# A four-layer perceiver: self-attention reordered without barriers, cross attention weights in fewer groups

### What is the reference?

```python
# layer 0: ALiBi biases          layer 1: rotary queries and keys, 4 key/value groups
# layer 2: q, k, v = silu(x W); directions q/(|q|+eps), then scaled by |q|, |k| and a scale per head
# layer 3: queries and keys through a latent: k_eff = W_dq.T @ W_uq.T @ W_uk
scores = where(causal, q @ k.T * scale (+ bias), -inf)
x = x + softmax(scores) @ v @ Wo (+ bo)
```

### Which lines change?

In cross attention the weighted values of blocks 0 and 1 follow step 2, those of 2 and 3 step 4; before, one block followed each of the steps 1 to 4. In self-attention each weight has a semaphore of its own and the barriers inside the stage go. Queries are masked block by block as they come; one pair of value copies comes ahead of the first exponentials and the rest behind them; the exponentials of the next group come behind the copies of this one's transposes; the output projection of a group comes behind the weighted values of the next. Rotary tables are multiplied in from PSUM and only the sum stays on GpSimd. For layer 2 the norms are summed by matmuls with tokens on the partitions (32 of 8 columns), root and ratio are taken on 256 elements, and the ratios are spread back with matmuls against the identity; its values are projected in the same function. In layer 3 the projections of x come before the products of the weights.

```diff
-WEIGHTED_AT = {1: (0,), 2: (1,), 3: (2,), 4: (3,)}
+WEIGHTED_AT = {2: (0, 1), 4: (2, 3)}
...
-            sp.dma_start(tile[:], by_rows(dram[name + n])).then_inc(st['weights'], 16)
+            sp.dma_start(tile[:], by_rows(dram[name + n])).then_inc(st['in_' + n], 16)
...
-    nc.all_engine_barrier()
...
         def scores(G):
             if G:
                 pe.wait_ge(*st.at('shifted', 2 * G))
             else:
-                pe.wait_ge(*st.at('q_masked', 4 * C))
+                pe.wait_ge(*st.at('table_parts', len(bias_parts)))
+                pe.wait_ge(*q_done(3))
+                pe.wait_ge(*k_done)
...
         def turn(G, i):
...
-            if G and i < 2:
-                pe.wait_ge(*st.at('x_added', 2 * (G - 1) + i + 1))
+            if G == 0 and i < 2:
+                pe.wait_ge(*st.at('values', 2 * (i + 1)))
+            if G >= 2 and i < 2:
+                pe.wait_ge(*st.at('x_added', 2 * (G - 2) + i + 1))
...
         for G in range(GROUPS):
             if G + 1 < GROUPS:
                 scores(G + 1)
-            if G:
-                out(G - 1)
             for i in range(4):
                 turn(G, i)
                 if i:
                     weighted(G, i - 1)
             weighted(G, 3)
+            if G:
+                out(G - 1)
...
-        for n in range(2):
-            for g in range(C):
+        masks = cst['pairmask'] if q_scale == 1.0 else q_masks
+        for g in range(C):
+            for n in range(2):
+                a.wait_ge(*q_done(2 * g + n))
                 for h in range(2):
                     a.activation(qm[:, g, 8 * n:8 * n + 8, h, :], qt[:, g, n * 512:(n + 1) * 512].rearrange("p (b s) -> p b s", s=S),
...
+        if L != 2:
+            values_out(0)
         exponentials(0)
+        if L != 2:
+            for n in range(1, T // 2):
+                values_out(n)
         for G in range(GROUPS):
-            if G + 1 < GROUPS:
-                exponentials(G + 1)
             for i in range(4):
...
                 a.copy(pt[i % 2][:], ps[:, TURN + i % 2, :]).then_inc(st['pt'], 1)
+            if G + 1 < GROUPS:
+                exponentials(G + 1)
...
+def rotated(k, st, name, w, qt, kt):
+    swapped = [st.tile(f"swapped{i}", [P, 512]) for i in range(4)]
+    blocks = [(x, n, m, slice(h * 512, (h + 1) * 512)) for x, n in ((qt, 'q'), (kt, 'k')) for m in range(C) for h in range(2)]
...
+        for i, (x, n, m, cols) in enumerate(blocks):
+            v.wait_ge(*st.at('rot_mm', i + 1))
+            if i >= 4:
+                v.wait_ge(*st.at('rot_sum', i - 3))
+            for u, (o, col, by) in enumerate(((x[:, m, cols], 'b' + n, 'cosine'), (swapped[i % 4][:], 'b' + n + 's', 'sine'))):
+                v.scalar_tensor_tensor(by_batch(o), by_batch(ps[:, 2 * (i % 4) + u, :]), k.col(name + col)[:, m:m + 1],
+                                       cst[by][:].unsqueeze(1).broadcast_to([P, 8, S]), ALU.add, ALU.mult).then_inc(st['rot_parts'], 1)
...
+            p.tensor_tensor(x[:, m, cols], x[:, m, cols], swapped[i % 4][:], ALU.add).then_inc(st['rot_sum'], 1)
...
+def silu_normed(k, st, name, w, qt, kt, headsel, vals):
...
+        for i in range(len(blocks)):
+            pe.wait_ge(*st.at('squares', i + 1))
+            for u in range(4):
+                t = 4 * (i % 2) + u
+                mm = pe.matmul(ps[:, NORMS, (4 * t + i // 2) * 8:(4 * t + i // 2 + 1) * 8], sq[:, i, u * P:(u + 1) * P], headsel[:],
+                               start=True, stop=True)
+        mm.then_inc(st['norm_mm'], 1)
+        pe.wait_ge(*st.at('silu', 8))
+        pe.wait_ge(*st.at('values', T))
+        for i in range(len(blocks)):
+            pe.wait_ge(*st.at('ratio', 3 + i // 4))
+            for u in range(4):
+                t = 4 * (i % 2) + u
+                mm = pe.matmul(ps[:, i, u * P:(u + 1) * P], wide[:, t, i // 2, :], k.cst['ident'][:], start=True, stop=True)
+            mm.then_inc(st['spread'], 1)
...
+        for i, (x, n, m, cols) in enumerate(blocks):
+            v.wait_ge(*st.at('silu', i + 1))
+            v.tensor_tensor(sq[:, i, :], x[:, m, cols], x[:, m, cols], ALU.mult).then_inc(st['squares'], 1)
+        v.wait_ge(*st.at('norm', 1))
+        v.tensor_scalar(ratio[:], norm[:], 1e-6, None, ALU.add).then_inc(st['ratio'], 1)
+        v.wait_ge(*st.at('ratio', 1))
+        v.reciprocal(ratio[:], ratio[:]).then_inc(st['ratio'], 1)
+        v.wait_ge(*st.at('ratio', 2))
+        for i in range(2):
+            ratio_x, norm_x = (x[:, :, 2 * i:2 * i + 2, :].rearrange("p t c e -> p t (c e)").unsqueeze(3).broadcast_to([P, T, H, HD])
+                               for x in (ratio, norm))
+            v.tensor_tensor(wide[:, :, 2 * i:2 * i + 2, :].rearrange("p t c (e d) -> p t (c e) d", d=HD), ratio_x, norm_x,
+                            ALU.mult).then_inc(st['ratio'], 1)
```

More of the change, by code:

```diff
@@ L910, in begin_sp @@
         for n, tile in w.items():
-            sp.dma_start(tile[:], by_rows(dram[name + n])).then_inc(st['weights'], 16)
-        sp.dma_start(bias[:], dram[table]).then_inc(st['weights'], 16)
+            sp.dma_start(tile[:], by_rows(dram[name + n])).then_inc(st['in_' + n], 16)
         if L == 2:
-            sp.dma_start(headblk[:], dram['c_headblk']).then_inc(st['weights'], 16)
+            sp.dma_start(headsel[:], dram['c_headmask']).then_inc(st['in_headsel'], 16)
+        sp.dma_start(bias[:], dram[table]).then_inc(st['in_table'], 16)
         if row:
@@ L926, in begin_pool @@
         p.tensor_copy(ident_r[:], cst['ident'][:])
-        p.wait_ge(*st.at('weights', 16 * n_loads))
-        p.tensor_copy(bias_parts[0][:], bias[:]).then_inc(st['table_hi'], 1)
+        p.wait_ge(*st.at('in_table', 16))
+        p.tensor_copy(bias_parts[0][:], bias[:]).then_inc(st['table_parts'], 1)
         if L == 0:
-            p.wait_ge(*st.at('table_hi', 1))
-            p.tensor_tensor(bias_parts[1][:], bias[:], bias_parts[0][:].bitcast(F32), ALU.subtract)
+            p.wait_ge(*st.at('table_parts', 1))
+            p.tensor_tensor(bias_parts[1][:], bias[:], bias_parts[0][:].bitcast(F32), ALU.subtract).then_inc(st['table_parts'], 1)
     begin_sp()
@@ L941, in self_attention @@
         st.made(row=16)
-    st.made(weights=16 * n_loads)
+    st.made(zeroed=1, table_parts=len(bias_parts), in_table=16, **{'in_' + n: 16 for n in w})
+    if L == 2:
+        st.made(in_headsel=16)
     bv, src = None, XNT
     wv, wo = w.get('Wv'), w.get('Wo')
+    q_scale, own = 1.0, ()
     if L == 0:
+        nc.tensor.wait_ge(*st.at('in_Wq', 16))
         project_pe(k, st, w['Wq'], XNT, (0, 1), 'q_mm', 'q_out')
+        nc.tensor.wait_ge(*st.at('in_Wk', 16))
         project_pe(k, st, w['Wk'], XNT, (2, 3), 'k_mm', 'k_out')
         project_dve(k, st, qt, (0, 1), 'q_mm', 'q_out', scale)
-        project_act(k, st, kt, (2, 3), 'k_mm', 'k_out')
         st.made(q_mm=4, q_out=4, k_mm=4, k_out=4)
+        q_done, k_done, own = (lambda i: st.at('q_out', i + 1)), st.at('k_out', 4), ('q_mm', 'q_out', 'k_mm', 'k_out')
     elif L == 1:
-        rotated(k, st, name, w, qt, kt, scale)
-        bv = k.col(name + 'bv')
+        rotated(k, st, name, w, qt, kt)
+        bv, q_scale = k.col(name + 'bv'), scale
+        q_done, k_done, own = (lambda i: st.at('rot_sum', i + 1)), st.at('rot_sum', 8), ('rot_mm', 'rot_parts', 'rot_sum')
     elif L == 2:
-        silu_normed(k, st, name, w, qt, kt, headblk)
+        silu_normed(k, st, name, w, qt, kt, headsel, vals)
+        q_done, k_done = (lambda i: st.at('by_norm', i + 1)), st.at('by_norm', 8)
+        own = ('silu_mm', 'silu', 'squares', 'norm_mm', 'norm', 'ratio', 'spread', 'by_norm')
     else:
@@ L959, in self_attention @@
         wo = None
-    nc.all_engine_barrier()
+        q_done, k_done = (lambda i: st.at('q_out', i + 1)), st.at('k_out', 4)
+        own = ('uq_mm', 'uq_out', 'uv_mm', 'uv_out', 'uk_mm', 'uk_out', 'lat_mm', 'lat_out', 'ckv_mm', 'ckv_out', 'q_mm',
+               'q_out', 'k_mm', 'k_out')
     nsrc = wv.shape[1]
@@ L997, in values @@
         def values():
+            if L < 2:
+                pe.wait_ge(*st.at('in_Wv', 16))
             for t in range(T):
@@ L1021, in weighted @@
             if i == 0:
-                pe.wait_ge(*(st.at('ot', OUTS * G) if G else st.at('values', 2 * T // 2)))
+                pe.wait_ge(*(st.at('ot', OUTS * G) if G else st.at('values', T)))
             for h in range(2):
@@ L1034, in out @@
             pe.wait_ge(*st.at('ot', OUTS * (G + 1)))
+            if G == 0 and wo is not None:
+                pe.wait_ge(*st.at('in_Wo', 16))
             for u in range(2):
                 t = 2 * G + u
+                if G == GROUPS - 1:
+                    pe.wait_ge(*st.at('x_added', t - 1))
                 for c in range(C):
@@ L1045, in pe @@
         scores(0)
-        values()
+        if L != 2:
+            values()
         for G in range(GROUPS):
@@ L1089, in add_out @@
             v.bn_stats(k.stats[:, t, :], k.X[:, t, :])
+        if row:
```

(115 more changed lines are left out.)

21 lines of the change are left out of this document (6 added, 15 removed).

### What does the profiler show before the change?

One profiled execution on the slowest core, in us unless ns is written; L12 is line 12 of the kernel. 1 busy time (PEld: TensorE's weight loads), 2 busy tenths in 40 slices (PEclk: granted clock), 3 DMA queues, 4 the chain that ended last, 5 costly groups with the idle time before them and its releaser, 6 DMA issues. The chain is left out here.

```text
span 4395.3 us, 101979 instructions
## 1 busy us (share of the span) xinstructions
PE 3875.9 (88%) x42716; PEld 3199.2 (73%) x42716; DVE 2843.5 (65%) x7250; ACT 2145.3 (49%) x2954; POOL 1628.9 (37%) x1663
## 2 busy tenths in 40 slices
PE   8999999655999999868899999956797999999766
PEld 6888888424888888547688888835795888888556
DVE  6777777476777777632577777764345777777534
ACT  4555555343555555231355455523563555555334
POOL 3443442201333232210465565521683332322137
PEclk9999999777999999976899999977898999999878
DMA  3211213001111111000211111100552111110025
GB/s 90 62 54 51 61 50 96 15 22 45 35 36 42 32 42 28 18 20 1 75 50 61 50 50 62 32 12 5 194 189 75 39 39 35 43 32 24 12 89 177
DMA packets 125592, 235.96 MB, mean 54 GB/s; under 512 B 9792, under 2 KB 114768, under 8 KB 121296
## 3 DMA queue, kind: packets, MB, share of 16 engines
q1 hardware_dynamic: 117744, 172.40, 13.3%
q0 software_dynamic: 7392, 57.06, 3.6%
HBM read 208.45 MB, written 20.97 MB: 52 GB/s over the span
## 5 line engine op out<-in xcount | busy, mean ns | idle before, releaser
L599 ACT COPY prob_t<-ps 128x1024 f32<-128x1024 f32 x512 | 518.0, 1012 | 1181.8 <-PE ps L486 1181.8
L486 PE MATMUL ps<-c_ident,prob 128*128 128x128 f32 (+1 forms) x6656 | 921.7, 280 | 12.5 <-ACT prob L737 10.6
L486 PEld LDWEIGHTS ps<-c_ident,prob 128*128 128x128 f32 (+1 forms) x6656 | 712.6, 141 | 205.0 <-issue 183.3
L737 ACT ACTIVATE prob<-prob,nmx 128x1601 f32<-128x1601 f32 x512 | 828.7, 1625 | 1.2 <-DVE nmx L650 1.1
L502 PE MATMUL ps<-ctx,wk 128*128 128x400 f32 (+1 forms) x3072 | 689.0, 360 | 26.0 <-DVE vals L609 18.3
L516 PE MATMUL ps<-wv,ctx 128*128 128x256 f32 x4992 | 704.9, 289 | 3.7 <-DVE vals L609 3.1
L516 PEld LDWEIGHTS ps<-wv,ctx 128*128 128x128 f32 x4992 | 618.4, 185 | 17.3 <-DVE vals L609 4.0
L641 DVE CUSTOM_DVE_ANT_0 prob<-ps,mk 128x400 f32<-128x400 f32 (+2 forms) x1024 | 526.2, 570 | 103.7 <-PE ps L474 99.2
L644 DVE TENSOR_SCALAR_CACHE_REDUCE prob<-ps 128x400 f32<-128x400 f32 (+2 forms) x1024 | 526.1, 570 | 85.6 <-PE ps L474 80.3
L599 DVE COPY prob_t<-ps 128x1024 f32<-128x1024 f32 (+1 forms) x384 | 402.4, 1048 | 270.2 <-PE ps L486 270.2
L502 PEld LDWEIGHTS ps<-ctx,wk 128*128 128x128 f32 x3072 | 535.3, 191 | 44.5 <-DVE vals L609 32.8
(11 more groups left out here) (342 smaller groups left out, 4430.6 us busy)
## 6 DMA issues: line engine op xcount, KB each, us to landing
raw_ctx<-in_ctx_t SPq DMA_DIRECT2D x120, 400.0 KB, 3.3
raw_ctx<-in_ctx_t SPq DMA_DIRECT2D x60, 402.0 KB, 5.2
raw_ctx<-in_ctx_t SPq DMA_DIRECT2D x60, 399.0 KB, 3.3
mk<-in_mask_f SPq DMA_DIRECT2D x32, 400.2 KB, 5.5
mk<-in_mask_i SPq DMA_DIRECT2D x16, 800.5 KB, 4.4
sorted<-zeros SPq DMA_DIRECT2D x2, 3840.0 KB, 20.5
rows<-sorted SPq DMA_DIRECT2D x30, 256.0 KB, 9.0
done<-done SPq DMA_DIRECT2D x30, 256.0 KB, 2.3
```

The lines of the kernel that those rows point to most:

```text
L486: mm = pe.transpose(ps[0:w, turn_bank(u, i) + a, r * P:(r + 1) * P], prob[u % 2][:, r, x * P:x * P + w], cst['ident'][:])
L599: copy(prob_t[0:w, ring(u, i), 0:nb, :], ps[0:w, turn_bank(u, i):turn_bank(u, i) + nb, :]).then_inc(st[sem], 1)
L737: a.activation(prob[h % 2][:, r, :], prob[h % 2][:, r, :], ACT.Exp, bias=nmx[:, r:r + 1], accum_out=den[h % 2][:, r:r + 1]).then_inc(st['e ...
```

### What were the times without the change?

| what | value |
|---|---|
| median of 3 runs | 4396.65 us (4395.05 to 4397.58) |
| profiled execution, its own time | 4396.63 us |
| profiled execution, span | 4395.3 us |
| TensorE matmul, VectorE, ScalarE, GpSimd busy | 88%, 65%, 49%, 37% |
| cross attention of layer 1, 1085 to 1795 us: TensorE busy | 701.55 of 710 us, granted clock 1.00 |
| self-attention, 776 to 882 us (layer 0): TensorE busy | 74.34 of 106 us, granted clock 0.77 |
| 1817 to 1930 us (layer 1) | 72.95 of 113 us, clock 0.77 |
| 2893 to 3020 us (layer 2) | 63.86 of 127 us, clock 0.69 |
| 4100 to 4200 us (layer 3) | 63.09 of 100 us, clock 0.76 |

### Did it help?

The edit saved 3.9% of the run time.

The changed kernel takes 4225.98 us (median of 4 runs, 4224.29 to 4229.49) against 4397.11 us before: a ratio of 0.9612, 95% interval 0.9595 to 0.9628, or 171 us less. The profiled execution took 4226.6 us and spans 4225.3 us; TensorE's matmuls are busy for 91% of it.

The account below looks back on a forecast made before the run. TensorE was taken to bound cross attention, while chains through other engines leave it idle in self-attention. Gains of 40 us and about 109 us, together 149, gave 4248 us, 8 times in 10 between 4205 and 4300 us.

Parts of the forecast that it names:

- the group loop of self-attention: Self-attention, groups after the first: outputs behind the weights remove the residual-add wait; 10 us a layer counted.
- the start: Self-attention before the first scores: masking and rotating per block brings them some 5, 17, 15 and 5 us earlier.
- the stretch from the first scores to the first transposes: Self-attention: one value copy, not four, ahead of the first exponentials, and the granted clock kept; 8 us a layer.
- cross attention: Weighted matmuls in three groups a half instead of five: 51 us, of which 40 kept because moved matmuls were filler.
- The 109 us written for self-attention: Self-attention in all four layers: its gains written as 24 + 32 + 32 + 21, about 109 us.
- 4 us a group, 10 us a layer: Self-attention, each later group: the residual-add wait goes, but exponentials now follow the transpose copies; net gain counted.
- the wait of 6.12 us for the residual add: Self-attention, each later group: TensorE waits 6.12 us before the transposes; outputs behind the weights would remove it.
- the 17 us forecast: Self-attention of layer 1: first scores some 17 us earlier with queries masked and rotated per block.
- the granted clock that was to be kept: Self-attention, around the first exponentials: clock not lost in the gap, part of the 8 us a layer.
- The 0.4 us a half: Cross attention: two fixed group costs of 0.20 us go per half, 51 us over 32 halves in 4 layers.
- bank 7 and the transpose banks: Cross attention: ScalarE emptied these behind the matmuls moved from steps 1 and 3, so 40 us kept of 51.
- The strongest way to end slower: Cross attention: without filler TensorE waits over 1 us for bank 7 in all 128 halves, 130 us or more; slower 0.04.

### Why the prediction came out in its range, and where its terms were wrong

The forecast was 4248 us, between 4205 and 4300; measured were 4225.98, 171 us less than before where 149 were forecast. The mechanisms were the ones named, but the terms were mis-sized in opposite ways, so part of the closeness of the total is luck: the group loop of self-attention gave 36 us more than counted and the start 10 us more, the stretch from the first scores to the first transposes 12 us less and cross attention some 20 us less. The 109 us written for self-attention are also not the sum of its terms: 42 us for the start, 8 us a layer for earlier exponentials and 10 us a layer for the group loop make 114.

- The main cause is the order of work in the group loop of self-attention (transposes, weighted values, output projection and softmax of four groups). Its four stretches, from the first transposes to the last residual addition, lost 75.8 of the 171 us, and with both old orders put back 76.7 us came back. The earlier start gave 52.4 us, the earlier first transposes 20.1. With the new grouping in cross attention alone the kernel fell only from 4395.46 to 4374.3 us, by 21.2.
- The step that failed: "I count 4 us a group, 10 us a layer" for that loop, 40 us in all. It measured 75.8 us, 16.8 to 23.1 a layer. The forecast saw only the wait of 6.12 us for the residual add, put it in each later group, and took the move of the exponentials behind the transpose copies as a cost. In the rows of the kernel before, that wait stands in groups 1 and 2 (6.1 us each, 7.45 in layer 3) and hardly in group 3 (0.17 us, 0.39 in layer 3), and group 0 has one of 3.5 us for ScalarE's copies; together they are 65.6 us in the four layers. The move is a gain: with the exponentials ahead, ScalarE waits for the next group's scores to be shifted and holds back copies that are ready. Putting that order alone back cost 66.6 us, with 5.34 us of idle TensorE in each of three groups of layer 0; putting the output projection alone back (its addition moved up on VectorE) cost 40.2 us; both together cost 76.7 us. Either old order alone brings back more than half of the time, so the two are not additive: each alone closes the loop from one group's transposes through the next group's softmax (TensorE waits 5.34 us a group for ScalarE's copies in the one case, 3.30 us for the residual add in the other).
- The clock plays a part, but as a consequence: behind a 5.34 us gap the matmuls ran at 0.68 us per 32 instead of 0.46, at a granted clock of 0.53 instead of 1.00, the lower of the two levels (1.2 and 2.4 GHz). Over the four stages that is about 15 us of busy time.
- The start of self-attention, forecast at 42 us, measured 52.4. Layer 1 gave the 17 us forecast (16.9); layers 0, 2 and 3 gave 2 to 5 us more each, though in layer 3 a wait of 3.65 us for the masks only moved behind the first scores. With a barrier of all engines put back between the projections and the masks the kernel took 4239.35 us, 13.4 us more. Rows of the rest: the last rotary sum of layer 1 ended 11.7 us earlier in its stage, and the norm chain of layer 2 took 30.7 us from the last silu of a key to the first scores instead of 50.5, with 5.3 us of barrier and masks in the latter.
- From the first scores to the first transposes 20.1 us came, where 32 were forecast. Layers 0 and 2 gave 8.8 and 7.5 us, near the 8 us counted; layers 1 and 3 gave 3.2 and 0.6. The 19 us of layer 0 from the first scores to the first exponentials were taken for every layer, but before they were 16.1 in layer 1 and 12.9 in layer 3. In layer 3 the masks are waited for in this stretch now, and in layer 1 the granted clock that was to be kept was not: it was 0.73 there. Three other profiles with the same code for this stretch show 1.00 and 13.0 us in place of 17.45.
- Cross attention, forecast at 40 us after a sum of 51, gave 19.3 us in the trace and 21.2 us alone. The 0.4 us a half was right where nothing else interfered: even halves of layer 1 fell by 0.45 us (0.13 us for each pair of merged groups, the rest at the changed transitions). Odd halves grew by 0.14 us. The forecast saw that weights in steps 1 and 3 were filler, but named bank 7 and the transpose banks, which ScalarE empties; what ran out was the slack of the score banks, which VectorE empties. With GpSimd's context split held until VectorE had written the heads, the 0.51 us wait went, cross attention was 21.8 us shorter in the trace and the kernel took 4201.44 us.
- The strongest way to end slower was more than 1 us of wait a half in all 128 halves, 130 us or more and an end near 4410 us (with the 109 us of self-attention the sum is 4418). What came was a wait of 0.51 us in odd halves of layers 0, 1 and 3.

Why that one write slows is bracketed by rows of layer 1: of VectorE's operations that ran while GpSimd split context, only the write of the heads, which takes both its tensors from SBUF, lengthened (0.28 to 0.82 us); the products (0.29 us), key copies (0.63) and score reductions (0.57) that take a tensor from PSUM kept their times. By the Trainium skill, SBUF — State Buffer, "Who interferes with whom", a VectorE instruction with two SBUF inputs contends with a GpSimd instruction that reads SBUF, over ports that are an exclusive lock, and issue order decides which of the two blocks. The trace agrees: GpSimd's operation began at 1449.20 us, before the write at 1450.37, and ended at 1451.10, the write at 1451.19.

By the Trainium skill, TensorEngine Tiling (Array Packing), "Key Properties", a change of tiling mode drains the engine. The trace agrees in direction: two groups of 16 weighted matmuls hold TensorE for 1.14 us, one of 32 for 1.01. No run separates the mode change from other costs of a group.

### What carries over to other kernels?

When a loop is software-pipelined over several engines, write down each engine's program order and look for an instruction that waits for the next iteration ahead of one that only needs this iteration: moving that single block can be worth more than the wait that the profile names last, and where two such blocks lie in series, taking out one leaves the other. Filler that TensorE does between two uses of a bank is slack for the engine that empties it; before moving it, measure that slack in every kind of iteration, as one of two may carry an extra conflict. A gain in clock from closing a gap belongs to that gap and is not counted beside it, nor as certain: the first scores of layer 1 stayed at the lower level here.

### What did the runs show of the hardware that was not expected?

A VectorE write of 128x64 elements with both tensors in SBUF took 0.28 us alone and 0.82 us behind a 1.90 us GpSimd operation on SBUF, while 128x400 operations reading PSUM kept 0.57 and 0.63 us in the same overlap. Behind a TensorE gap of 5.34 us 32 matmuls took 0.68 instead of 0.46 us. The length of a gap did not settle it: behind 2.10 us without matmuls ahead of the last group's transposes the granted clock was 0.52 in layer 0 of the changed kernel, and 1.00 behind the same 2.10 us in layer 1. The norm sums show what narrow matmuls with a weight load each cost: 64 records of 8 columns took 8.61 us in layer 2, 0.13 us each, at a granted clock of 0.82, and the 64 loads of 128x128 weights for them kept the weight-load side busy for 8.51 us of it.

```profile
2838.13 8.61 PE L1286 MATMUL ps<-headsel,squares 128*128 128x8 f32 x64
```
